# Query and key projections of two token tiles, moved from the attention loop into the scan

### What is the reference?

```python
def step(buf, q_i):                                  # 448 steps, one after the other
    ki = jnp.concatenate([buf, jnp.zeros((B, 1, D), feature.dtype)], axis=1)
    alpha = softmax(jnp.einsum('bwd,d->bw', q_i[:, None, :] * ki, w2_w) + w2_b[0])
    v_i = jnp.einsum('bwd,bw->bd', ki, alpha)
    return jnp.concatenate([buf[:, 1:, :], v_i[:, None, :]], axis=1), v_i
...
def _moe_attn(x, Wq, Wk, Wv, Wo, Wsel_v, Wsel_o):
    q = _rope(jnp.einsum('bsd,hdp->bhsp', x, Wq))
    k = _rope(jnp.einsum('bsd,hdp->bhsp', x, Wk))
    gv = _gate(x, Wsel_v)
    v = jnp.einsum('bsd,bhse,hedp->bhsp', x, gv, Wv)
    att = softmax(jnp.einsum('bhsp,bhtp->bhst', q, k) / np.sqrt(P))
    o = jnp.einsum('bhst,bhtp->bhsp', att, v)
    go = _gate(x, Wsel_o)
    return jnp.einsum('bhsp,bhse,hepd->bsd', o, go, Wo)
```

### What was edited?

Queries and keys of pairs 1 to 7 for the first two token tiles are projected in the scan, in four of its tiles: 7 projections for each of the two token tiles, spread over two scan tiles. ScalarE copies each out of PSUM, GpSimd rotates them, and SyncE stores them in DRAM, one token tile at a time. In the attention loop the projections and rotations of slots 2 and 4 are replaced by one, in slot 2, for the last two token tiles, and SyncE loads the two stored tiles of the next pair behind the gates of each even head. The second copy of the rounded keys of pairs 1 to 7 is no longer a ScalarE copy but a DMA from ScalarE's queue. The transposition of the next pair's first head moves from slot 6 to slot 4, and its second head's values from slot 3 to slot 6. One step of a sigmoid in the scan moves from u = 7 to u = 6.

```diff
-T_HEAD1, T_QK, T_HEAD0 = 0, (2, 4), 6
-T_VALUES = (1, 3)
+T_HEAD1, T_QK, T_HEAD0 = 0, 2, 4
+T_VALUES = (1, 6)
...
-V_TRANSPOSE, V_EXP, V_LOG, V_SIGMOID, X1_STATS, X1_MOMENTS = (0, 2), (0, 5), (0, 7), (0, 9), (0, 12), (0, 13)
+V_TRANSPOSE, V_EXP, V_LOG, V_SIGMOID, X1_STATS, X1_MOMENTS = (0, 2), (0, 5), (0, 6), (0, 9), (0, 12), (0, 13)
...
+PAIRS_AHEAD = (((5, 6, 7), (11, 2, 13), (13, 3, 15)), ((2, 6, 5), (5, 5, 7), (7, 3, 9), (13, 2, 15)))
+KNOWN_AHEAD, LATER_PAIRS = 2, PAIRS - 1
...
+            for t in range(KNOWN_AHEAD):
+                sp.wait_ge(s["ahead_ready"], LATER_PAIRS * (t + 1))
+                sp.dma_start(qk_dram[t], qk_ahead[:].rearrange("p n a r -> p (n a r)")).then_inc(s["ahead_stored"], 16)
...
+            def load_queries_keys(hp):
+
+                sp.wait_ge(s["qk_transposed"], 2 * hp)
+                rows_ = qk_dram[:, :, (hp - 1) * 4 * PD:hp * 4 * PD].rearrange("t p r -> p t r")
+                sp.dma_start(qk_sb[:, 0:KNOWN_AHEAD, :, :].rearrange("p t a r -> p t (a r)"), rows_).then_inc(s["qk_loaded"], 16)
...
                 load_gates(h, slice(0, S), gates_loaded(h))
+                if h % 2 == 0 and h // 2 + 1 < PAIRS:
+                    load_queries_keys(h // 2 + 1)
...
+            def rotate_ahead(t, begin, end):
+
+                pool.wait_ge(s["ahead_moved"], t * LATER_PAIRS + end)
...
+                op(turned[:, :, 0:hr], x[:, :, hr:NROT], table(sin_t, 0, hr), ALU.mult)
+                op(turned[:, :, hr:NROT], x[:, :, 0:hr], table(sin_t, hr, NROT), ALU.mult)
+                op(x[:, :, 0:NROT], x[:, :, 0:NROT], table(cos_t, 0, NROT), ALU.mult)
+                nc.gpsimd.tensor_tensor(x[:, :, 0:NROT], x[:, :, 0:NROT], turned, ALU.add).then_inc(s["ahead_ready"], end - begin)
...
+                for i, (_, bank_, taken) in enumerate(PAIRS_AHEAD[j] if j < len(PAIRS_AHEAD) else ()):
...
+                        to = qk_ahead[:, n % LATER_PAIRS, :, :].rearrange("p a r -> p (a r)")
+                        nc.scalar.copy(to, bank[bank_][:, 0:256]).then_inc(s["ahead_moved"], 1)
...
+            def keys_by_dma(n, head):
+
+                qa, ka = halves[head], halves[1 - head]
+                act.wait_ge(s["qk_high"], 2 * n + head + 1)
+                act.dma_start(kh[qa, head, :].bitcast(F32), sk[ka, head, :].bitcast(F32)).then_inc(s[f"kh_moved_{head}"], 16)
...
+                    if t == T_HEAD1 + 1 and not first:
+                        keys_by_dma(b * PAIRS + hp, 1)
+                    if t == T_HEAD0 + 1 and not ending:
+                        keys_by_dma(b * PAIRS + hp + 1, 0)
...
-                    if t == T_HEAD1 + 1 and not first:
-                        keys_again(b * PAIRS + hp, 1)
...
-                    if t == T_HEAD0 + 1 and not ending:
-                        keys_again(b * PAIRS + hp + 1, 0)
...
-                    if t in T_QK and not ending:
-                        rotate(*following, T_QK.index(t))
+                    if t == T_QK and not ending:
+                        rotate(*following, 1)
...
+            def project_ahead(m, u):
+
+                for i, (made, bank_, _) in enumerate(PAIRS_AHEAD[known(m)[1]] if known(m)[1] < len(PAIRS_AHEAD) else ()):
+                    n = pair_ahead(m, i)
+                    if u == made and n is not None:
+                        t, pair = divmod(n, LATER_PAIRS)
...
+                        project(bank[bank_][:, 0:256], pair + 1, t).then_inc(s["ahead_mm"], 1)
...
             def transpose_head(n, head):
 
                 if head == 0:
-                    pe.wait_ge(s["qk_ready"], 2 * n + 2)
+                    pe.wait_ge(s["qk_ready"], n + 2)
+                    if n:
+                        pe.wait_ge(s["qk_loaded"], 16 * n)
...
                         if st == 0:
-                            pe.wait_ge(s["kh_ready"], 2 * pair + head + 1)
+                            if pair:
+                                pe.wait_ge(s[f"kh_moved_{head}"], 16 * pair)
+                            else:
+                                pe.wait_ge(s["kh_ready"], head + 1)
```

More of the change, by code:

```diff
@@ L92 @@
 UNITS_FROM, VALUES_TO = 3, TILES_OF_TOKENS
+PAIRS_AHEAD = (((5, 6, 7), (11, 2, 13), (13, 3, 15)), ((2, 6, 5), (5, 5, 7), (7, 3, 9), (13, 2, 15)))
+KNOWN_AHEAD, LATER_PAIRS = 2, PAIRS - 1
+AHEAD_FROM = (0, len(PAIRS_AHEAD[0]))
 class Chain:
@@ L113, in done, with build @@
         self.written(self.count(ins))
-def build(nc, ins, out, gates_dram):
+def build(nc, ins, out, gates_dram, qk_dram):
     with ExitStack() as ctx:
@@ L188, in build @@
         wraw = early("wraw", [P, 2, 512])
+        qk_ahead = early("qk_ahead", [P, LATER_PAIRS, 4, PD])
+        ahead_turned = early("ahead_turned", [P, 2 * 4, NROT])
         v_units = early("v_units", [P, 2 * PAIR_SLOTS, E * PD])
@@ L272, in build @@
             x2_ready x2_transposed xtn_ready logits e_gate e_held xhi_ready xlo_ready
-            v_mm qk_mm vm_ready v_ready qk_ready qk_transposed qk_high kh_cleared kh_ready qk_low
+            ahead_mm ahead_moved ahead_ready ahead_stored qk_loaded v_mm qk_mm vm_ready v_ready qk_ready qk_transposed qk_high kh_cleared kh_ready kh_moved_0 kh_moved_1 qk_low
             s_mm s_max s_exp p_transposed pT_ready o_mm o_ready o_turned u_ready uT_sb uT_low wo_split sum_inverted y_mm yT_ready z_transposed
@@ L323, in half_values, with pair_ahead @@
             return n if t is not None and 0 <= n < 2 * H else None
+        def pair_ahead(m, i):
+            t, j = known(m)
+            if not t or j >= len(PAIRS_AHEAD) or i >= len(PAIRS_AHEAD[j]):
+                return None
+            return (t - 1) * LATER_PAIRS + AHEAD_FROM[j] + i
         def value_slots(t, d):
@@ L366, in _ @@
                 load_output_weights(h)
+            for t in range(KNOWN_AHEAD):
+                sp.wait_ge(s["ahead_ready"], LATER_PAIRS * (t + 1))
+                sp.dma_start(qk_dram[t], qk_ahead[:].rearrange("p n a r -> p (n a r)")).then_inc(s["ahead_stored"], 16)
+            sp.wait_ge(s["ahead_stored"], 16 * KNOWN_AHEAD)
+            def load_queries_keys(hp):
+                sp.wait_ge(s["qk_transposed"], 2 * hp)
+                rows_ = qk_dram[:, :, (hp - 1) * 4 * PD:hp * 4 * PD].rearrange("t p r -> p t r")
+                sp.dma_start(qk_sb[:, 0:KNOWN_AHEAD, :, :].rearrange("p t a r -> p t (a r)"), rows_).then_inc(s["qk_loaded"], 16)
             known_columns = slice(0, KNOWN * P)
@@ L373, in _ @@
                     load_gates(h, columns, s[sem_])
+                if i == 0:
+                    load_queries_keys(1)
             for h in range(GATE_SLOTS, H):
@@ L590, in known_values, with table @@
                     .then_inc(s["known_values"], 1)
+            def rotate_ahead(t, begin, end):
+                pool.wait_ge(s["ahead_moved"], t * LATER_PAIRS + end)
+                x = qk_ahead[:, begin:end, :, :].rearrange("p n a r -> p (n a) r")
+                n, hr = 4 * (end - begin), NROT // 2
+                turned = ahead_turned[:, 0:n, :]
+                def table(rows_, a, z):
+                    return rows_[:, t:t + 1, a:z].to_broadcast([P, n, z - a])
+                op(turned[:, :, 0:hr], x[:, :, hr:NROT], table(sin_t, 0, hr), ALU.mult)
+                op(turned[:, :, hr:NROT], x[:, :, 0:hr], table(sin_t, hr, NROT), ALU.mult)
+                op(x[:, :, 0:NROT], x[:, :, 0:NROT], table(cos_t, 0, NROT), ALU.mult)
+                nc.gpsimd.tensor_tensor(x[:, :, 0:NROT], x[:, :, 0:NROT], turned, ALU.add).then_inc(s["ahead_ready"], end - begin)
             def after_old_norm(m):
@@ L598, in after_old_norm @@
                         known_x2(t)
+                        if t:
+                            rotate_ahead(t - 1, 1, 3)
                     elif j == 2:
                         hold_gates(t)
+                        if t:
+                            rotate_ahead(t - 1, 5, 7)
                     elif j == 3:
@@ L619, in after_mean_products @@
                         known_x1(t)
+                        if t:
+                            rotate_ahead(t - 1, 0, 1)
                     elif j == 1:
                         known_xt_split(t)
+                        if t:
+                            rotate_ahead(t - 1, 3, 5)
                     elif j == 2:
@@ L815, in ahead @@
                             take_half(t, n, bank[bank_])
+                for i, (_, bank_, taken) in enumerate(PAIRS_AHEAD[j] if j < len(PAIRS_AHEAD) else ()):
+                    n = pair_ahead(m, i)
+                    if u == taken and n is not None:
+                        if n >= LATER_PAIRS:
+                            act.wait_ge(s["ahead_stored"], 16)
+                        act.wait_ge(s["ahead_mm"], n + 1)
+                        to = qk_ahead[:, n % LATER_PAIRS, :, :].rearrange("p a r -> p (a r)")
+                        nc.scalar.copy(to, bank[bank_][:, 0:256]).then_inc(s["ahead_moved"], 1)
                 if (j, u) == V_EXP:
@@ L893, in keys_again @@
                 act.wait_ge(s["qk_high"], m + 1)
-                if m < 2:
```

(60 more changed lines are left out.)

### What did one profiled run look like?

One profiled execution on the slowest core, in us unless ns is written; L12 is line 12 of the kernel. 1 busy time (PEld: TensorE's weight loads), 2 busy tenths in 40 slices (PEclk: granted clock), 3 DMA queues, 4 the chain that ended last, 5 costly groups with the idle time before them and its releaser, 6 DMA issues.

```text
span 693.8 us, 18119 instructions; the slowest of 8 cores (692.3 to 693.8 us)
## 1 busy us (share of the span) xinstructions
PE 581.7 (84%) x3849; PEld 462.9 (67%) x3849; DVE 638.6 (92%) x5433; ACT 531.9 (77%) x2260; POOL 325.2 (47%) x646
## 2 busy tenths in 40 slices
PE   3466656899996689999668999888999999999996
PEld 2343434676664467666446766677899999999985
DVE  2899999999999999999999999978799899999866
ACT  2798888888887788888778888745777887887852
POOL 1444454777754367775536767407134224225001
PEclk9555555555555555555555555579999999999999
DMA  4122212000000000000000000041435545455310
GB/s 111 33 77 76 64 28 67 2 2 1 2 1 3 1 2 2 2 3 2 1 2 2 3 0 2 2 103 24 102 78 120 109 94 123 89 117 114 91 32 17
DMA packets 18061, 29.58 MB, mean 43 GB/s; under 512 B 1824, under 2 KB 5792, under 8 KB 17952
## 3 DMA queue, kind: packets, MB, share of 16 engines
q1 hardware_dynamic: 17952, 28.41, 18.2%
HBM read 27.88 MB, written 0.52 MB: 41 GB/s over the span
## 4 chain that ended last, share of the span: by engine, by line
DVE 55%; PE 36%; POOL 3%; issue 3%; ACT 2%; DMA 0%; POOLq 0%; DVEq 0%; ACTq 0%
DVE terms L1073 10%; DVE terms L1040 9%; DVE bank L1050 8%; PE bank L1687 8%; DVE k_scores L1065 7%; PE bank L1706 7%; DVE terms L1053 6%; DVE terms L1060 5%; PE bank L1356 5%; DVE coeffs L1078 4%; PE bank L1469 2%; PE bank L1720 2%; PE bank L1719 2%; PE bank L1520 2%; PE bank L1449 1%
## 5 line engine op out<-in xcount | busy, mean ns | idle before, releaser
L1449 PE MATMUL bank<-base_scores,raw 32*32 32x31 f32 (+15 forms) x896 | 131.1, 230 | 81.6 <-DVE raw L1060 67.0
L1449 PEld LDWEIGHTS bank<-base_scores,raw 32*32 32x32 f32 x896 | 79.2, 135 | 153.9 <-DVE raw L1060 134.7
L762 ACT ACTIVATE bank<-k_scores,shift 32x32 f32<-32x32 f32 x448 | 140.1, 313 | 48.8 <-DVE k_scores L1065 34.0
L771 ACT ACTIVATE k_scores<-bank,coeffs 32x31 f32<-32x31 f32 (+1 forms) x448 | 121.8, 272 | 18.2 <-PE bank L1449 8.3
L1073 DVE CUSTOM_DVE_ANT_0 terms<-k_scores,bank 32x32 f32<-32x32 f32 x446 | 113.5, 255 | 2.6 <-ACT k_scores L771 1.1
L1065 DVE SCALAR_TENSOR_TENSOR k_scores<-bank,score,shift 32x1 f32<-32x1 f32 x447 | 91.0, 204 | 0.0
L1040 DVE CUSTOM_DVE_ANT_0 terms<-k_scores,bank 32x32 f32<-32x32 f32 x447 | 88.8, 199 | 0.0
L1053 DVE CUSTOM_DVE_ANT_0 terms<-k_scores,bank 32x32 f32<-32x32 f32 x447 | 80.2, 179 | 0.0
L1060 DVE CUSTOM_DVE_ANT_0 terms<-coeffs,bank 32x32 f32<-32x32 f32 x448 | 76.4, 170 | 0.0
L1050 DVE RECIPROCAL bank<-bank 32x1 f32<-32x1 f32 x448 | 73.2, 163 | 1.4 <-ACT bank L762 1.2
L502 POOL TENSOR_TENSOR vm<-vm 128x256 f32<-128x256 f32 (+1 forms) x32 | 19.0, 594 | 115.5 <-DVE vm L1177 114.3
(11 more groups left out here) (267 smaller groups left out, 1726.6 us busy)
## 6 DMA issues: line engine op xcount, KB each, us to landing
gate_ring<-gates_dram SPq DMA_DIRECT2D x28, 512.0 KB, 7.1
wraw<-in_wsplit SPq DMA_DIRECT2D x21, 256.0 KB, 2.7
wo<-in_wo SPq DMA_DIRECT2D x16, 256.0 KB, 8.0
gate_ring<-gates_dram SPq DMA_DIRECT2D x4, 384.0 KB, 6.7
gate_ring<-gates_dram SPq DMA_DIRECT2D x4, 128.0 KB, 5.3
rows<-in_rows SPq DMA_DIRECT2D x1, 320.0 KB, 5.1
xs<-in_x SPq DMA_DIRECT2D x1, 256.0 KB, 3.1
w<-in_w SPq DMA_DIRECT2D x1, 256.0 KB, 5.4
```

The costliest lines, as they stand in the source:

```text
L762: nc.scalar.activation(by_slot(e_row[n % 2]), row(m, u), ACT.Exp, bias=shift[:, n % 2:n % 2 + 1], scale=-1.0, accum_out=z_row[n % 2]).then ...
L771: nc.scalar.activation(key_block(m)[:, u, after(u):], column_bank[:, 0:ROWS - after(u)], ACT.Identity, scale=coeffs[:, m % 2, 1, c:c + 1]) ...
L1449: nc.tensor.matmul(column_bank[:, 0:ROWS - after(u)], raw[:, n % 4, 0:1].to_broadcast([KEYS, KEYS]), base_scores[:, m % 2, after(u):ROWS], ...
```

### How fast was the old version?

| | before |
|---|---|
| time, median of 3 runs | 695.79 us |
| the profiled execution's own time | 695.57 us |
| its span on the slowest core | 693.8 us |
| busy VectorE / TensorE / ScalarE / GpSimd | 638.6 / 581.7 / 531.9 / 325.2 us |
| weight loads of TensorE | 462.9 us |
| read from HBM, written to it | 27.88 MB, 0.52 MB |

### What happened to the run time?

The kernel now needs 0.82% more time.

The changed kernel takes 701.69 us (median of 6 runs, 700.63 to 702.22) against 695.69 us before, a ratio of 1.0082 with a 95% interval of 1.0072 to 1.0093. It is 6.0 us slower. One run of the kernel before and one of the fourth experiment, in which a die was slower at a lower granted clock (717.8 and 716.9 us), are left out of all the times here.

The account below looks back on a forecast made before the run. TensorE was taken to bound the attention stage and VectorE the scan: 695.8 - 5.0 (projections) - 0.5 (fewer stalls) + 0.5 (fuller scan tiles), about 690.8 us, 8 times in 10 between 687.5 and 696.0.

Parts of the forecast that it names:

- expected to save 5 us: Attention stage, pairs 1 to 7: removed projections all lie on the chain of waits, 7 x 0.71 = 5.0 us go.
- That one projection, 0.71 us, leaves each pair: Attention pairs 1 to 7: one of two rounds of query and key projections goes, 0.71 us each.
- That TensorE sets the pace all through the pair: Attention stage: the chain of waits runs through PE alone, slot after slot, about 25.1 us a pair.
- That the work moved into the scan is nearly free: Scan, four tiles: VectorE's chain hides 14 projections, ScalarE copies and GpSimd rotations; 0.5 us allowed for fuller tiles.
- That the loads from DRAM land in time, after about 10 us: Attention pairs: stored tokens asked for in slot 0 land after about 10 us, needed by slot 4, about 12 us later.
- The way in which the prediction saw the time end at 701 us, late loads: Attention pairs: loads land late behind gates, TensorE waits 1.5 us a pair, 10.5 against 5; slower by over 0.2%: 0.16.
- That ScalarE and VectorE lose work, do not set the pace, and can only help by up to 1 us: Attention pairs: VectorE loses one rotation, ScalarE two 64x512 copies; at most 1 us altogether, by fewer short PE stalls.
- That the new order of the slots costs nothing: Attention pairs: the forecast's sum holds no term for the moved slots.

Follow-up runs that it names:

- the fourth experiment: Changed kernel with the slots of before and the second keys still moved by DMA, issued at the start of slots 7 and 1: 701.34 us, ratio 1.008.

### Why was the prediction wrong?

**Main cause.** The change moved half of the query and key projections of 7 pairs of heads out of the attention loop and was expected to save 5 us; it is 6.0 us slower because two waits, both ahead of ScalarE's exponential, grew by 1.24 us in each pair of heads while only 0.70 us of projections left it. The first is the DMA that moves the second copy of the keys: it was issued from ScalarE's own queue at the start of a slot, right behind the operation whose result it moves. With that one issue moved to the end of the slot the kernel took 695.9 us instead of 701.7. The second is that a subtraction of VectorE runs into GpSimd's split of output weights just ahead of the rotation and the next head's turn (1.36 instead of 0.68 us). With that split cut to 16 of 512 columns the kernel took 696.9 us; with both edits 692.6 us. Without the waits the pairs would have given the expected gain; with them they lost 3 to 4 us, and most of the rest of the 6.0 us goes with a lower clock of the slowest core, told below.

**That one projection, 0.71 us, leaves each pair: right. That TensorE sets the pace all through the pair: only as long as ScalarE keeps up.** With that issue moved and that split cut a pair takes 24.36 us where no data is late, against 25.08 before, 0.72 less. What was not seen is that ScalarE has no slack around the turn of a head: in the changed kernel its work stands in the chain from 559.89 to 563.01 us without a gap.

**That the work moved into the scan is nearly free: right.** The first and last step lie 429.6 us apart, against 429.4 before: 0.2 us where 0.5 had been allowed.

**That the loads from DRAM land in time, after about 10 us: right in the changed kernel.** They land 7.7 us after issue, and from 470 to 672 us no core has a load or the move of the keys in its chain. The way in which the prediction saw the time end at 701 us, late loads, gives nearly the measured number for a reason that did not happen: that is luck. The margin is small, though. With the issue moved, three of the eight cores had a load of gates in the chain around pair 0, one of them also the moved keys; with both waits away the profiled core waited once more, 0.40 us for keys that took 10.17 us to land.

**That ScalarE and VectorE lose work, do not set the pace, and can only help by up to 1 us: this is the step that failed.** It counted busy time taken off: two copies of 0.62 us from ScalarE, one rotation from VectorE. It had no term for the DMA issue that replaces each copy. The copy had run at the end of a slot, beside TensorE's work. The DMA issue put in its place waits, at the start of the slot, until the rounded keys are written, and then holds ScalarE's queue for 0.47 us; the next copy starts 0.58 us later, and TensorE with it. Perfetto Trace Analysis of the Trainium skill (section "DMA Instruction — HWDGE (DVE, Sync)") says that the sequencer is free for its next instruction only when the descriptors are made. The trace agrees: the issue ends at 563.01 us and the copy starts at 563.11. With the former slots and this DMA the kernel took 701.3 us, with the former slots and ScalarE's copies 695.2 us, so the DMA costs as much in either order of the slots.

**That the new order of the slots costs nothing: a second term left at nothing, without a reason.** It cost 0.67 us a pair. The subtraction that makes the second rounded part of the gated output was slow in slot 3 before as well (1.33 us), but there the head was turned three slots later. Now the head is turned in the next slot, and ScalarE starts on the rounded queries and keys 1.37 us after the slot's scores (561.34 and 559.97 us), against 0.69 us before (563.41 and 562.72 us). SBUF — State Buffer of the Trainium skill (section "SBUF: two separate sides") has a rule for it: a VectorE operation with two SBUF inputs and a GpSimd operation that reads SBUF lock each other out for a whole instruction. The trace agrees: the subtraction ends 0.55 us after GpSimd's operation, and before the change GpSimd's own 0.32 us sum took 0.70 us when it started inside a subtraction. Putting the old slots back, with ScalarE's copies, did not avoid the meeting: with one rotation less GpSimd starts earlier and hits the subtraction of slot 5 (1.24 us); that kernel took 695.2 us, and 692.7 us with that split cut.

**Pair 0 and the clock, which the prediction did not speak of.** Seven pairs times 0.53 us (25.61 - 25.08) are at most 3.7 us; on six of the eight cores the second pair ran without the collision. Over the runs the mean core lost 4.5 us, the slowest 5.5. In the profiled executions, the mean core starts pair 1 1.2 us later than before, loses 2.6 us in pairs 1 to 6 and 0.4 behind them; the slowest core starts pair 1 3.8 us later. What sets it apart is the clock: in 486 to 494 us its granted clock was 0.57, while the fastest core had 1.00 and started pair 1 at 492.6 us, no later than the cores of before. With the issue moved, no core was below 0.80 there. That the longer waits cause the drop was not tested, and one row speaks against so simple a cause: just before it, in 478 to 486 us, TensorE was busy 6.12 us on the slowest core and 6.01 us on the fastest, which kept its clock. Why one core and not another loses it stays open.

### What carries over to other kernels?

A DMA issue is not free on an engine that computes: put behind the operation whose result it moves, it stops the queue until that result is written and for the issue itself. Here that made the next operation 0.58 us late in each pair, while the copy it replaced, 0.62 us at the end of a slot, had delayed nobody. Issue it after the work that others wait for. And when work is taken from one engine, ask what moves forward in time on the others, and whether it now meets something: with the former slots a split of GpSimd moved onto a subtraction of VectorE and gave back 0.5 us of 0.7 in each pair; with the new ones a meeting that had cost nothing came to stand right ahead of the turn of a head and cost 0.67 us.

### What did the runs show of the hardware?

- A DMA issued from ScalarE's queue runs beside ScalarE's own operations if its wait is over: 0.47 us of issue inside a copy that ran at the same time (558.36 and 558.19 us), at no cost seen. It was issued before an exponential that stands ahead of it in the program had started (558.67 us).
- A 128 KB move between partitions of SBUF took 7.6 us from issue to landing beside the loads of the same stretch, against 0.62 us for ScalarE's copy of the same data. On other cores it took up to 10.2 us.
- One program at one time: in the same 8 us the cores had granted clocks of 0.57, 0.79 and 1.00. The spread between the cores' spans was 4.7 us (695.6 to 700.3) against 1.5 us before, and the slowest counts.
